# Two 3x3 offset convolutions in a rounded format on high and low parts, corner arithmetic in pieces, late table rows

**Profiler page.** One profiled execution on the slowest core, in us unless ns is written; L12 is line 12 of the kernel. 1 busy time (PEld: TensorE's weight loads), 2 busy tenths in 40 slices (PEclk: granted clock), 3 DMA queues, 4 the chain that ended last, 5 costly groups with the idle time before them and its releaser, 6 DMA issues. The chain is left out here.

```text
span 3732.3 us, 35634 instructions
## 1 busy us (share of the span) xinstructions
PE 2484.9 (67%) x13568; PEld 1898.7 (51%) x13568; DVE 2337.0 (63%) x2906; ACT 812.6 (22%) x1361; POOL 1693.9 (45%) x1502
## 2 busy tenths in 40 slices
PE   2877997995777899545677777776913544555541
PEld 2767896893333799522455545554313433444431
DVE  5992887125999488644566666662064666666656
ACT  1341553103332355200111111122101111111100
POOL 2000002005888011067677777731047777777720
PEclk7995998798989899767788888887955555555555
DMA  1000000101000101233233433411023333333311
GB/s 29 1 1 10 1 1 7 26 1 26 0 1 0 38 18 35 58 95 105 78 110 109 118 109 110 118 48 29 8 75 102 103 102 101 101 102 103 101 51 26
DMA packets 128628, 210.48 MB, mean 56 GB/s; under 512 B 46230, under 2 KB 84782, under 8 KB 127711
## 3 DMA queue, kind: packets, MB, share of 16 engines
q0 software_dynamic: 62208, 169.95, 15.7%
q1 hardware_dynamic: 66271, 38.52, 4.1%
HBM read 179.73 MB, written 26.28 MB: 55 GB/s over the span
## 5 line engine op out<-in xcount | busy, mean ns | idle before, releaser
L1921 POOL DMA_INDIRECT l3g_rows<-l_table,l_index x648 | 628.5, 970 | 196.9 <-issue 195.7
L1921 POOL DMA_INDIRECT l2f_rows<-l_table,l_index x648 | 620.8, 958 | 197.3 <-issue 190.9
L1971 PE MATMUL l2f_ps_sampled<-l2f_rows,ident 128*128 128x512 f32 (+1 forms) x1152 | 417.6, 523 | 182.3 <-DVEq L1983 148.2
L1971 PEld LDWEIGHTS l2f_ps_sampled<-l2f_rows,ident 128*128 128x128 f32 x1152 | 215.5, 223 | 388.6 <-issue 199.0
L1653 POOL TENSOR_TENSOR l1w_point<-l1w_hat_x,l1w_hat_a 128x1296 f32<-128x1296 f32 x100 | 291.1, 2951 | 248.2 <-ACT l1w_hat_x L1614 202.0
L1939 DVE TENSOR_TENSOR l2f_rows<-l2f_rows,l2f_ps_near_weight 128x2304 f32<-128x2304 f32 x72 | 183.8, 2553 | 273.4 <-DMA l2f_rows<-l_table,l_index 271.9
L1696 PE MATMUL l1w_ps_acc<-l1w_part,ident 128*128 128x384 f32 x600 | 235.3, 539 | 116.0 <-DVE l1w_part L1673 115.9
L1945 DVE TENSOR_REDUCE l3g_sampled<-l3g_rows 128x576 f32<-128x2304 f32 x72 | 293.3, 4074 | 2.5
L2218 PE MATMUL l3g_ps_turn<-ident,l3g_sampled 128*128 128x128 f32 (+1 forms) x360 | 94.1, 426 | 223.1 <-DVE l3g_sampled L1945 223.1
L1696 PEld LDWEIGHTS l1w_ps_acc<-l1w_part,ident 128*128 128x128 f32 x600 | 116.5, 206 | 234.5 <-DVE l1w_part L1673 142.9
L2226 PE MATMUL l3g_ps_out<-l_taps_w,l3g_sampled_t 128*128 128x64 f32 (+1 forms) x720 | 183.8, 427 | 61.2 <-ACT l3g_sampled_t L2264 61.2
(11 more groups left out here) (533 smaller groups left out, 5163.5 us busy)
## 6 DMA issues: line engine op xcount, KB each, us to landing
l2f_rows<-l_table,l_index POOLq DMA_INDIRECT x648
l3g_rows<-l_table,l_index POOLq DMA_INDIRECT x648
l_table<-l2x_xp SPq DMA_DIRECT2D x24, 320.0 KB
l_table<-late_xn SPq DMA_DIRECT2D x24, 320.0 KB
l_table<-l1f_next_zeros SPq DMA_DIRECT2D x4, 648.0 KB
load_x_channels<-in_x SPq DMA_DIRECT2D x4, 576.0 KB
v_image<-l_v_halo SPq DMA_DIRECT2D x16, 144.0 KB
out<-store_out_channels SPq DMA_DIRECT2D x4, 576.0 KB
```

Source lines behind the costliest of these rows:

```text
L1921: pool.indirect_dma_start(out=self.rows[s % NBUF][:, k], out_offset=None, in_=self.table, in_offset=bass.IndirectOffsetOnAxis(ap=self.inde ...
L1971: mm = pe.matmul(out, self.ident[:], self.gather.rows[n][:, points, q * C:(q + 1) * C], start=(q == 0), stop=(q == CORNERS - 1))
```

**Old kernel.**

- profiled execution: 3734.03 us, span 3732.3 us, granted clock 0.761
- busy: TensorE 2484.9 us, VectorE 2337.0, GpSimd 1693.9, ScalarE 812.6
- granted clock by fortieths (93.3 us), in tenths: 7995998798989899767788888887955555555555
- l1a: begins at 614.9 us
- l1a convolution: 864 matmul records of 128x216, 182.8 us; VectorE adds the bias in 36 operations of 608 ns
- l2c: 1565.1 to 1597.1 us; first gathered rows weighed at 1614.3 us
- l3a: begins at 2560.8 us; halo done at 2588.8, last offsets at 2698.7 us
- l3c: 2704.4 to 2738.1 us
- table writes after the last row is made (layer 3's table): issued 2551.4 to 2557.8 us, 12 DMAs

**Reference program.**

```python
x = x + L0_conv(ln_c(x)); t = t + L0_ffn(ln_t(t))   # wavelet attention
x = x + L1_conv(ln_c(x))   # offsets, aw = conv3x3(x, off_w), sigmoid(conv3x3(x, attn_w)): 144 + 72 channels
t = t + L1_ffn(ln_t(t))
x = x + L2_conv(ln_c(x))   # pointwise offsets (18 channels), bilinear gather at 9 taps, depthwise sum
t = t + L2_ffn(ln_t(t))
x = x + L3_conv(ln_c(x))   # om = conv3x3(x, w_off): 27 channels; masked bilinear gather at 9 taps, product
t = t + L3_ffn(ln_t(t))
...
# L2 and L3: y = base_y + oy; y0 = floor(y); the four corners of (y, x), each with its weight
idx = (clip(yi) * W + clip(xi)); g = take_along_axis(feat, idx); out += g * (wgt * valid)
```

**Change tried.** It does four things. (1) The halo turning splits each normalised slot into a high part (the upper bits) and the rest, and stacks these two parts of one slot on 128 rows instead of two neighbouring slots. The weights are split in the same way, stacked twice, and lie side by side, so nine products a slot in the rounded float32 format (F32R) give both columns of sums; in layer 1 VectorE adds the two halves, in layer 3 a matmul with a stacked identity does. (2) The corner arithmetic works on pieces of 18 slots, both axes in one operation. In layer 3 each piece stands behind its part of the convolution; in layer 2 the first piece stands at the start of l2f and the others between the first slots that are sampled. (3) The last two rows of each gather table are written at the start of the next stage. (4) The base positions are loaded once, in l1f, and the scratch memory of l1a is lent from the offsets tile.

```diff
+ROWS_EARLY = (NCH - 1) * CH // BX
 # PointwiseNext.sync, TableNext.sync
-        for i in range(BY):
+        for i in range(ROWS_EARLY):
 # mixture_ffn, sync
+            if sampling:
+                for i in range(ROWS_EARLY, BY):
+                    write_table_row(sp, sampling.gather.table, sampling.corners.source, i, sampling.gather.table_written)
 # mixture_ffn, vector; CORNERS_AT = (1, 4, 7)
+            if sampling:
+                sampling.corners.vector(dve, 0)
             dve.sem_inc(s["y_read"], 2)
...
+                        if c == 0 and k in CORNERS_AT:
+                            sampling.corners.vector(dve, CORNERS_AT.index(k) + 1)
                         sampling.weigh(dve, c * ROUNDS + r, n, k, c)
...
+class HaloParts:
...
+    def tensor(self, pe):
+        for i in range(BY):
+            pe.wait_ge(self.split, i + 1)
+            if i >= 2:
+                pe.wait_ge(self.copied[i % 2], i // 2)
+            for j in range(BX):
+                mm = pe.transpose(self.ps[i % 2][:, j * P:(j + 1) * P], self.parts[i % 2][:, j].rearrange("p q c -> p (q c)"), self.ident[:])
+            mm.then_inc(self.turned, 1)
+
+    def _own_row(self, eng, copy, i):
+        eng.wait_ge(self.turned, i + 1)
+        flat = self.xs[:, i + 1, 1:1 + BX].rearrange("p j n -> p (j n)")
+        copy(flat.bitcast(F32R), self.ps[i % 2][:, 0:BX * P]).then_inc(self.copied[i % 2], 1)
...
+    def vector(self, dve, ln=None):
+        for i in range(BY):
+            if ln:
+                dve.wait_ge(ln.ready, ln.slots_ready((i + 1) * BX))
+            if i >= 2:
+                dve.wait_ge(self.turned, i - 1)
+            x, part = self.xn[:, i * BX:(i + 1) * BX], self.parts[i % 2]
+            high_part(dve, part[:, :, 0], x).then_inc(self.high, 1)
+            dve.wait_ge(self.high, i + 1)
+            dve.tensor_tensor(part[:, :, 1], x, part[:, :, 0], ALU.subtract).then_inc(self.split, 1)
...
 # offset_attention, tensor
                 for n in range(S):
                     i, j = divmod(n, BX)
-                    if n % 2 == 0 and n >= 6:
-                        pe.wait_ge(s["off"], n // 2 - 2)
+                    if n >= 3:
+                        pe.wait_ge(s["off"], n - 2)
                     taps = halo.taps(i, j)
-                    bank = ps_o[n // 2 % 3][:, n % 2 * NOFF:(n % 2 + 1) * NOFF]
-                    for y in range(3):
-                        pe.matmul(bank, taps[y][0], pair_w[:, y], start=(y == 0), stop=False)
-                    for y in range(3):
-                        mm = pe.matmul(bank, taps[y][1], last_w[:, y], start=False, stop=(y == 2))
-                    if n % 2:
-                        mm.then_inc(s["conv"], 1)
+                    for k9, rows in enumerate(taps):
+                        mm = pe.matmul(ps_o[n % 3][:, 0:2 * NOFF], rows.bitcast(F32R), packed[:, k9].rearrange("p a o -> p (a o)").bitcast(F32R),
+                                       start=(k9 == 0), stop=(k9 == 8))
+                    mm.then_inc(s["conv"], 1)
 # offset_attention, vector
                 ln.vector(dve, link)
-                halo.vector(dve)
-                dve.wait_ge(s["w_ready"], 3)
-                for n in range(S // 2):
+                dve.wait_ge(s["w_read"], 1)
+                high_part(dve, mask, whole).then_inc(s["w_split"], 1)
+                dve.wait_ge(s["w_split"], 1)
+                dve.tensor_copy(packed[:, :, 0].bitcast(F32R), mask).then_inc(s["w_split"], 1)
+                dve.tensor_tensor(packed[:, :, 1].bitcast(F32R), whole, mask, ALU.subtract).then_inc(s["w_split"], 1)
+                halo.vector(dve, ln)
+                dve.wait_ge(s["w_ready"], 2)
+                for n in range(S):
                     dve.wait_ge(s["conv"], n + 1)
-                    dve.tensor_tensor(off[:, 2 * n:2 * n + 2], ps_o[n % 3][:, 0:2 * NOFF].rearrange("p (k o) -> p k o", k=2),
-                                      bias[:].unsqueeze(1).to_broadcast([P, 2, NOFF]), ALU.add).then_inc(s["off"], 1)
+                    dve.tensor_tensor(off[:, n], ps_o[n % 3][:, NOFF:2 * NOFF], bias[:], ALU.add).then_inc(s["biased"], 1)
+                    dve.wait_ge(s["biased"], n + 1)
+                    dve.tensor_tensor(off[:, n], off[:, n], ps_o[n % 3][:, 0:NOFF], ALU.add).then_inc(s["off"], 1)
...
-def corner_points(nc, name, off, masked, weight, index, A, table_written):
...
+PIECE = 18
+class CornerPoints:
...
+    def vector(self, dve, p):
...
+        link(dve.tensor_tensor(at, self.off[:, sl, 0:2 * K2].rearrange("p s (k a) -> p a s k", a=2), self.base[:, :, sl], ALU.add))
+        link(dve.tensor_scalar(at, at, -2.0, size + 2.0, ALU.max, ALU.min))
+        link(dve.tensor_scalar(whole, at, 2.0, None, ALU.add))
... the same operations as before, on 128 x 324 for both axes, 28 in all (30 with the mask)
+        dve.sem_inc(self.ready, 1)
 # Gather
     def open(self, pool):
         pool.sem_inc(self.read, NBUF)
+        if self.table_written:
+            pool.wait_ge(self.table_written, 16 * ROW_WRITES * BY)
...
         for s in slots:
+            if self.corners and s % PIECE == 0:
+                pool.wait_ge(self.corners.ready, s // PIECE + 1)
 # layer 3, sync, tensor
+                for i in range(ROWS_EARLY, BY):
+                    write_table_row(sp, table, xn, i, written)
+                sp.wait_ge(written, 16 * ROW_WRITES * BY)
...
-                    out = ps_w[n % 2][0:NO, 0:HALF_ROW * P]
-                    taps = halo.taps(i, h * HALF_ROW, HALF_ROW)
-                    for y in range(3):
-                        pe.matmul(out, pair_w[:, y], taps[y][0], start=(y == 0), stop=False)
-                    for y in range(3):
-                        mm = pe.matmul(out, last_w[:, y], taps[y][1], start=False, stop=(y == 2))
+                    out = ps_w[n % 2][0:C, 0:HALF_ROW * P]
+                    for k, rows in enumerate(halo.taps(i, h * HALF_ROW, HALF_ROW)):
+                        mm = pe.matmul(out, packed[:, k].bitcast(F32R), rows.bitcast(F32R), start=(k == 0), stop=(k == 8))
                     mm.then_inc(s["made"], 1)
...
-                        mm = pe.transpose(ps_o[m % 2][:, k * NO:(k + 1) * NO], chan[n % 2][:, j], ident[0:NO, 0:NO])
+                        mm = pe.matmul(ps_o[m % 2][:, k * NO:(k + 1) * NO], chan[n % 2][:, j], stack_ident[:], start=True, stop=True)
 # layer 3, vector
                 for m in range(S // PER):
                     dve.wait_ge(s["conv"], (m + 1) * PER // HALF_ROW)
...
+                    dve.wait_ge(s["off"], m + 1)
+                    corners.vector(dve, m)
```

More of the change, by code:

```diff
@@ L718, in sync_start @@
     def sync_start(self, sp):
+        base, image_base, base_loaded = self.bases
+        for a, name in enumerate(("base_y", "base_x")):
+            sp.dma_start(base[:, a], self.A[name]).then_inc(base_loaded, 16)
+        sp.dma_start(image_base[:], self.A["image_base"]).then_inc(base_loaded, 16)
         sp.dma_start(self.pw[:], self.A["L2_conv_pw_w"]).then_inc(self.loaded, 16)
@@ L894, in mixture_ffn @@
         ROUNDS = CH // NBUF
+        CORNERS_AT = (1, 4, 7)
         CONSTS = 4 if following else 3
@@ L1323, with __init__, pool, _edge_row @@
 HI, HJ = BY + 2, BX + 2
+class HaloParts:
+    PIECE = BX
+    READY = 3
+    def __init__(self, st, xn, ident, parts=None):
+        self.xn, self.ident = xn, ident
+        self.parts = parts or [st.sb(f"halo_parts{n}", [P, BX, 2, C]) for n in range(2)]
+        self.xs = st.sb("halo_slots", [P, HI, HJ, P])
+        self.ps = [st.ps(f"halo_turn{n}", [P, 2 * BANK]) for n in range(2)]
+        self.zeroed, self.high, self.split, self.turned = (st.sem(f"halo_{n}") for n in ("zeroed", "high", "split", "turned"))
+        self.copied = [st.sem(f"halo_copied{n}") for n in range(2)]
+        self.rows = st.sem("halo_rows")
+        self.ready = st.sem("halo_ready")
+    def pool(self, pool):
+        for edge in (self.xs[:, 0], self.xs[:, HI - 1], self.xs[:, 1:HI - 1, 0], self.xs[:, 1:HI - 1, HJ - 1]):
+            pool.memset(edge, 0.0).then_inc(self.zeroed, 1)
+    def tensor(self, pe):
[10 more added lines that the diff above has]
+        copy(flat.bitcast(F32R), self.ps[i % 2][:, 0:BX * P]).then_inc(self.copied[i % 2], 1)
+    def _edge_row(self, copy, dst, src, to, of):
+        v = self.xs[:, :, 1:1 + BX].rearrange("p i j (b Y X) -> p i j b Y X", b=B, Y=NY)
+        for b in range(B):
+            last = copy(v[:, dst, :, b, to].rearrange("p j Y X -> p j (Y X)").bitcast(F32R), v[:, src, :, b, of].rearrange("p j Y X -> p j (Y X)"))
+        return last
+    def _edge_col(self, copy, dst, src, to, of):
+        v = self.xs[:].rearrange("p i j (b X) -> p i j b X", X=NX)
+        return copy(v[:, :, dst, :, to].bitcast(F32R), v[:, :, src, :, of])
+    def scalar(self, act):
+        copy = lambda out, in_: act.activation(out, in_, ACT.Copy)
+        act.wait_ge(self.zeroed, 4)
+        for i in range(BY):
+            self._own_row(act, copy, i)
+        for copied in self.copied:
```

(168 more changed lines are left out.)

85 lines of the change are left out of this document (47 added, 38 removed).

**Outcome.** Run time went down by 3.4%.

The changed kernel takes 3603.14 us (median of 4 runs, 3602.69 to 3606.26) against 3731.46 us: a ratio of 0.9658, interval 0.9641 to 0.9675, 128 us less. The range of 3530 to 3610 us holds it, near its upper end; 39 of the 167 us forecast did not come. The profiled execution has a span of 3600.9 us at a granted clock of 0.762, before 3732.3 us at 0.761, so the mean granted clock did not move.

The account below looks back on a forecast made before the run. The prediction took TensorE to bound both offset convolutions, with serial waits ahead of layer 2's first weighed rows. Savings of 51 (layer 1), 30 (layer 2) and 86 us (layer 3) sum to 167 us, so 3565 us, range 3530 to 3610.

Parts of the forecast that it names:

- Layer 1: forecast 51 us: Layer 1's offset convolution: 57 us less from nine rounded-format products a slot, about 6 us given back, net 51 us.
- the step that failed: Layer 1: six full-precision products priced at 91.8 + 91.0 us over 72 slots, 2.54 us a slot, against 1.76 us after.
- weight splitting: Layer 1: the weight split now stands ahead of the halo turning and gives back about 6 us.
- Layer 2: forecast 30 us: Layer 2, last normalisation to first weighed rows: one piece, about 11 us, before the first gather; about 30 us sooner.
- Layer 3: forecast 86 us: Layer 3's convolution, wait and arithmetic: about 67 us instead of 150; table writes leave, set-up costs 3; net 86 us.
- 57 were forecast: Layer 3's convolution: from 110 us to 53 us, at about 2.2 us for three slots.
- The set-up: Layer 3, ahead of the convolution: slower set-up costs 3 us.
- The tail behind the last offsets: Layer 3, after the convolution: one piece of about 12 us stays exposed, where 6 us of wait and 34 of arithmetic stood.
- The twelve table writes: Layer 3: twelve table writes leave the stage before it, 6 us saved.
- The way to slower: Both convolutions at the lower granted clock, layer 1's taking 235 us, and pieces delaying gathers: 3745 us; chance of slower 0.02.

**Why the forecast was right in direction and 39 us too large.**

**The main cause of the measured outcome.** The kernel fell from 3731 to 3603 us, a ratio of 0.9658, because three stretches in which one engine worked and the others mostly waited became shorter: layer 3 from its last normalised chunk to its first weighed rows (206.9 to 128.9 us, 78 us), the same stretch of layer 2 (65.9 to 35.8 us, 30 us) and layer 1's offset stage (27 us). In layer 3 the larger share is the products: with the old halo and full-precision products put back and the corner pieces still beside them, the kernel was 52 us slower than the changed one; with the new products and the pieces behind the convolution, 34 us slower. Layer 2 is overlap in the main: with its four pieces ahead of the first gather the kernel was 35 us slower, more than that layer had gained, as four pieces cost 46 us where the arithmetic on all slots at once took 32. With layer 1's stage put back it was 26 us slower.

A smaller part belongs to the base positions, which the new kernel loads once, ahead of time, and to a stage less with its barrier. Before, the arithmetic of both layers stood behind that load; in layer 3:

```profile
2704.39 0.83 DVE L1866 TENSOR_TENSOR l3c_pos<-l_offsets,l3c_base_y 128x648 f32<-128x648 f32 x1 [5.70 <-DMA l3c_image_base<-in_image_base]
```

This wait of 5.7 us is gone. In layer 2 the arithmetic began 16.8 us after the last scaling before the change, 12.8 with all table rows still written early, and 9.6 in the changed kernel, so some 4 us there are not the table writes'; and its first gather now follows the arithmetic by 0.9 us instead of 3.1. About 12 of the 128 us are thus neither products nor overlap; that is read from the traces, and no run took this part of the change alone.

**Where the 39 us went.** Layer 1 brought 24 us less than forecast, layer 3 8 us less, layer 2 what was forecast; 4 us were lost outside the three stretches, and the other 3 lie between the two profiled spans (131 us apart) and the medians (128 us).

**Layer 1: forecast 51 us, measured 27; the step that failed.** The forecast took what the six full-precision products of a slot cost from the busy times of their two groups, 91.8 + 91.0 us over 72 slots, 2.54 us a slot. In this trace the records of alternating rows of matmuls overlap, and the overlap is counted in both groups. By their first and last starts the old products ran from 700.4 to 859.4 us, 159 us, 2.2 us a slot; the two tile views of the kernel before and the one of the changed kernel:

```profile
L1531 PE MATMUL l1a_ps_offsets<-l1a_pair_w,l1a_halo_slots x432: 346/346/674, 700.4 to 858.3; 128*128 128x216 f32 x144
...
L1533 PE MATMUL l1a_ps_offsets<-l1a_last_w,l1a_halo_slots x432: 346/346/567, 702.6 to 859.4; 128*128 128x216 f32 x144
```

```profile
L1632 PE MATMUL l1a_ps_offsets<-l1a_packed,l1a_halo_slots x648: 353/359/707, 705.1 to 833.9; 128*128 128x432 f32 x162
```

The new ones took 129 us, close to the 126 forecast from a start-to-start time. So the saving in the convolution is 30 us, not 57. The first product came 88.7 us after the stage's begin instead of 85.5, with 5.4 us of weight splitting now ahead of the halo, which took 3 back (6 were forecast): 27 us, which the run with layer 1 put back confirms with 26. The trace of the kernel before already said it: from 694 to 860.4 us TensorE was busy 165.8 us in all, less than the two groups' 182.8. The Trainium skill warns, in "Perfetto Trace Analysis", section "Identifying the Most-Contended Engine", that matmul busy time is not a good measure of how near a kernel is to its limit, because pipelined matmuls look smaller in the trace. This trace agrees that busy time misleads, but the error goes the other way when groups are added: with the old stage put back, rows of 1.26 us start 1.09 us apart, so the sum came out too large.

**Layer 2: forecast 30 us, measured 30.** The steps hold: one piece (11.5 us) stood before the first gather in place of 32 us of arithmetic (the forecast says 34, which is layer 3's), the arithmetic began 7 us sooner, and the first gather followed it 0.9 us later instead of 3.1. The three other pieces disappeared into VectorE's waits for gathers; from the first weighed rows to the end of that stage both kernels take 936.4 us.

**Layer 3: forecast 86 us, measured 78, from errors that partly cancel.** The convolution itself went from 105.7 to 62.2 us (first product to last offsets), 43.5 saved where 57 were forecast (110 to 53, where the 110 are counted from the end of the halo, 3.5 us ahead of the first product). Three slots cost 2.49 us, not 2.2: from start to start nine products take 1.72 and the turning matmuls 0.78, one set after the other on TensorE, in the timeline of the changed kernel:

```profile
2551.37 1.79 PE L2195 MATMUL l3a_ps_w<-l3a_halo_slots,l3a_packed 128*64 128x384 f32 x9
...
2553.09 0.85 PE L2206 MATMUL l3a_ps_offsets<-l3a_stack_ident,l3a_offset_channels 64*128 64x27 f32 x6
...
2553.87 1.79 PE L2195 MATMUL l3a_ps_w<-l3a_halo_slots,l3a_packed 128*64 128x384 f32 x9
```

That makes 60 us for 24 such sets. The other 2.4 us are the start: the first 18 products took 5.8 us where 3.4 are usual, at a granted clock of 0.52 (from 2532.3 to 2538.1 us), the lower of the two levels, 1.2 GHz; afterwards it was 1.00.

```profile
2532.34 5.85 PE L2195 MATMUL l3a_ps_w<-l3a_halo_slots,l3a_packed 128*64 128x384 f32 x18 [1.63 <-DVE l3a_packed L2246]
```

The pieces beside the convolution are not to blame: with them moved behind it its pace stayed at 14.96 us for 18 slots. The set-up, forecast 3 us slower, was 8 us faster (31.5 to 23.8 us from the stage's begin to the first product): the first slot of the halo is turned 1.4 us after the stage's begin, where before the halo stood behind the loading and turning of the weights and began after 7.8 us. The tail behind the last offsets shrank by 27 us, 26 being forecast. So 13.5 us too much for the convolution and 6 for the table writes (below) stand against 11 too little for the set-up and 1 for the tail: that layer 3 came within 8 us of its forecast is partly luck.

**The twelve table writes: 6 us forecast in layer 3, none measured.** Layer 3's first stage began 10.2 us after the last scaling before, 10.5 after the change, and 10.5 with all rows written early again. So the writes were not what its begin waited for, but something that ended as late; what it is, no row shows, and it was not tried. In layer 2 the same move brought 3 us, counted in its 30.

**The way to slower did not come.** The forecast's case for a slower kernel was both convolutions at the lower clock and gathers delayed by the pieces. From first to last product the granted clock of layer 1's convolution was 0.99 in both kernels, nearly all of it at the higher of the two levels, 2.4 GHz; in layer 3's it was 0.97 before and 0.95 after. Behind its first weighed rows layer 2 took 936.4 us in both kernels, so the pieces delayed nothing that counted.

**What to carry to other kernels.**

Price a run of matmuls from the start of one to the start of the next, or from the first start to the last, never from the sum of the busy times of groups that alternate: here the sum was 183 us for 159 us of work, and it made a saving of 30 us look like 57. Serial arithmetic between two stages is worth most when it is cut so that only its first part stands before the next stage's bottleneck; here the parts together cost 40% more (46 us against 32), and the three behind the first were still free in layer 2. Before a transfer is moved out of a stage's end, look at what else ends there: taking twelve writes out of one end brought 3 us and out of the other nothing.

**What the runs showed of the hardware.**

A VectorE operation can be held for the length of GpSimd's memsets. In the changed kernel's timeline of layer 3's begin (VectorE, then GpSimd):

```profile
2509.81 4.46 DVE L84 TENSOR_SCALAR l3a_halo_parts<-late_xn 128x384 int32<-128x384 int32 x1
...
2514.78 0.35 DVE L84 TENSOR_SCALAR l3a_halo_parts<-late_xn 128x384 int32<-128x384 int32 x1
```

```profile
2509.58 4.48 POOL L1359 MEMSET l3a_halo_slots<- 128x1024 f32 x4
```

The same operation takes 0.35 us alone and 4.46 us beside the memsets, and it ends 0.2 us after the last of them; the subtraction behind it takes 0.56 us in both places. Before the change it was seen in layer 1, where a 128x18 operation took 5.66 us beside memsets of 5.77 us and 0.18 us later. The Trainium skill states in "SBUF — State Buffer", section "SBUF: two separate sides", that VectorE and GpSimd take a shared pair of ports as an exclusive lock for a whole instruction, and that the other one blocks; on VectorE's side this is said of operations in a mode that uses both port pairs. This trace agrees that the operation is blocked, and shows it held beyond one instruction, until the last of the four memsets; that the ports are the cause is not shown here. What it costs here was not tried; at most 4 us lie in that stretch of layer 3 (4.46 less 0.35).
